# Row normalisation on ScalarE, routing weights carried with the sorted rows, and expert rows added to the residual by accumulating DMAs

### What is the reference?

```python
x = x + xattn(layernorm(x), ctx, ...)
h = layernorm(x)
scores = softmax(h @ gate_w.T)                # 8 experts
topk_w, topk_idx = top_k(scores, 2)
topk_w = topk_w / (topk_w.sum(-1) + 1e-20)
moe = sum over the token's two experts e of topk_w[e] * ((silu(h @ w1e_gate) * (h @ w1e_up)) @ w2e)
shared = (silu(h @ sw1.T) * (h @ sw2.T)) @ sw3.T
out = x + moe + shared
```

### What does the change do?

Three things change. ScalarE writes the normalised rows as x times the inverse deviation plus a shift, and GpSimd computes only the small shift. Each group's two normalised weights are computed when its rows are placed and travel as two more columns of the sorted row; a sorted item picks its weight by three small VectorE operations more and multiplies on its copy out of PSUM. The reading back, multiplying and adding is replaced by 16 DMAs on GpSimd's queue that add rows of `token_y` to `x_sb`, one for each choice and group of four tiles; the second choice of a group waits for its first. Scatters stay at three in a slot, with one slot fewer in the attention phase (21 instead of 24 there, 43 instead of 40 in the second phase).

```diff
-ROW = EMBED + 2
+ROW = EMBED + 2 + TOP_K
-SCATTERED = SCATTERS * (TILES + 5 - SCATTER_SLOT)
+SCATTERED = SCATTERS * (TILES + 4 - SCATTER_SLOT)
...
     def place(self, dve, g, ps):
...
+        total, scale = keep.group_col[:, 0], keep.group_col[:, 1]
+        self.then(dve, nc.vector.tensor_tensor(total, keep.top[:, 0], keep.top[:, 1], ALU.add))
+        self.then(dve, nc.vector.tensor_scalar(total, total, 1e-20, None, ALU.add))
+        self.then(dve, nc.vector.reciprocal(scale, total))
+        self.then(dve, nc.vector.tensor_tensor(
+            keep.xn_all[:, tiles, EMBED + 2:], keep.top[:].rearrange("p n t -> p t n"),
+            scale.unsqueeze(2).to_broadcast([P, GROUP_TILES, TOP_K]), ALU.mult))
         nc.vector.tensor_copy(keep.row[:, :, tiles], keep.row_f[:]).then_inc(keep.row_ready, 1)
...
-                nc.gpsimd.tensor_scalar(xn_all[:, p, 0:EMBED], x_sb[:, p, :], mean_var[:, b, 0:1], rstd[:, b:b + 1],
-                                        ALU.subtract, ALU.mult).then_inc(xn_ready, 1)
+                nc.gpsimd.tensor_scalar(shift_by[:, b:b + 1], mean_var[:, b, 0:1], rstd[:, b:b + 1], -1.0,
+                                        ALU.mult, ALU.mult).then_inc(shift_ready, 1)
...
+            def normalise(p):
+                b = p % 2
+                act.wait_ge(shift_ready, p + 1)
...
+                nc.scalar.activation(xn_all[:, p, 0:EMBED], x_sb[:, p, :], ACT.Identity, bias=shift_by[:, b:b + 1],
+                                     scale=rstd[:, b:b + 1]).then_inc(xn_ready, 1)
...
+                if k >= 5:
+                    normalise(k - 5)
                 if b_on:
                     exponentials(k - 2, (2,))
...
-            for t in range(0, TILES, 2):
-                sp.wait_ge(summed, t + 2)
...
+            for g in range(TILES // GROUP):
+                first = ORDER[g * GROUP]
+                sp.wait_ge(returned[g], 16 * TOP_K)
+                sp.dma_start(io.out[first * P:(first + GROUP) * P, :].rearrange("(t p) f -> p t f", p=P),
+                             x_sb[:, first:first + GROUP, :]).then_inc(out_stored, 16)
...
-                pool.dma_start(chosen[:, tiles].rearrange("p t n f -> p t (n f)"),
...
+            def add_choice(g, n):
+                tiles = slice(ORDER[g * GROUP], ORDER[g * GROUP] + GROUP)
+                if n > 0:
+                    pool.wait_ge(returned[g], 16 * n)
+                elif (g + 1) * GROUP > SHARED_FIRST:
+                    pool.wait_ge(y_ready, MAX_TILES + (g + 1) * GROUP)
+                pool.dma_start(x_sb[:, tiles],
+                               io.token_y[0:TOP_K * TOKENS, :].rearrange("(t p n) f -> p t n f", p=P, n=TOP_K)
+                               [:, tiles, n], accum_op=ALU.add).then_inc(returned[g], 16)
+            early = SHARED_FIRST // GROUP
+            for groups in (range(early), range(early, TILES // GROUP)):
+                for n in range(TOP_K):
+                    for g in groups:
+                        add_choice(g, n)
...
+                    for choice, test in enumerate((ALU.is_equal, ALU.not_equal)):
+                        nc.vector.scalar_tensor_tensor(
+                            weight_parts[way][:, choice:choice + 1], x_in[way][:, EMBED + 1:EMBED + 2],
+                            less_eight[:, n:n + 1], x_in[way][:, EMBED + 2 + choice:EMBED + 3 + choice],
+                            test, ALU.mult).then_inc(weight_found, 1)
+                    dve.wait_ge(weight_found, (1 + TOP_K) * (n + 1))
+                    nc.vector.tensor_tensor(weight[way][:], weight_parts[way][:, 0:1], weight_parts[way][:, 1:2],
+                                            ALU.add).then_inc(rows_read, 1)
...
-                    nc.vector.tensor_copy(y_sb[k % WAYS][:], y_ps[b][:, 0:EMBED]).then_inc(y_ready, 1)
+                    dve.wait_ge(rows_read, k - SHARED_FIRST + 1)
+                    nc.vector.tensor_scalar(y_sb[k % WAYS][:], y_ps[b][:, 0:EMBED], weight[k % WAYS][:], None, ALU.mult
+                                            ).then_inc(y_ready, 1)
...
-                        total = nc.vector.scalar_tensor_tensor(
-                            x_sb[:, tile, :], chosen[:, tile, n, :], weight[:, n, tile:tile + 1],
-                            x_sb[:, tile, :], ALU.mult, ALU.add)
```

More of the change, by code:

```diff
@@ L104, in softmax @@
         keep, nc, p = self.keep, self.nc, self.keep.scores
-        tiles = slice(g * GROUP_TILES, (g + 1) * GROUP_TILES)
         dve.wait_ge(keep.exp_done, g + 1)
@@ L109, in softmax @@
         self.then(dve, nc.vector.tensor_tensor(p[:], p[:], self.by_tile(keep.group_col[:, 1]), ALU.mult))
-        self.then(dve, nc.vector.reduce_max(keep.top[:, 0, tiles], p[:], AX.X))
+        self.then(dve, nc.vector.reduce_max(keep.top[:, 0], p[:], AX.X))
     def choose(self, dve, g, n, less_eight):
         keep, nc, p, w = self.keep, self.nc, self.keep.scores, self.keep.work
-        tiles = slice(g * GROUP_TILES, (g + 1) * GROUP_TILES)
-        self.then(dve, nc.vector.tensor_tensor(w[:], p[:], self.by_tile(keep.top[:, n, tiles]), ALU.is_equal))
+        self.then(dve, nc.vector.tensor_tensor(w[:], p[:], self.by_tile(keep.top[:, n]), ALU.is_equal))
         self.then(dve, nc.vector.scalar_tensor_tensor(w[:], w[:], -float(EXPERTS), self.all_tiles(keep.iotas[:, 0]),
@@ L134, in second_choice @@
         keep, nc = self.keep, self.nc
-        tiles = slice(g * GROUP_TILES, (g + 1) * GROUP_TILES)
-        self.then(dve, nc.vector.reduce_max(keep.top[:, 1, tiles], keep.scores[:], AX.X))
+        self.then(dve, nc.vector.reduce_max(keep.top[:, 1], keep.scores[:], AX.X))
         self.choose(dve, g, 1, keep.group_col[:, 0])
@@ L234, in attention_phase @@
         var_eps, rstd = sb("a_var_eps", [P, 2], F32), sb("a_rstd", [P, 2], F32)
+        shift_by = sb("a_shift_by", [P, 2], F32)
         score_ps = [psum(f"score_ps{b}", [P, 512], F32) for b in range(2)]
@@ L309, in attention_phase @@
         eps_ready, rstd_ready, xn_ready = sem("a_eps_ready"), sem("a_rstd_ready"), sem("a_xn_ready")
+        shift_ready = sem("a_shift_ready")
         sorter = Sorter(nc, keep)
@@ L467, in small_keys, with scale_and_shift @@
                                         ).then_inc(k3_ready, 1)
-            def normalise(p):
+            def scale_and_shift(p):
                 b = p % 2
@@ L479, in normalise @@
                 pool.wait_ge(rstd_ready, p + 1)
-                if p == SCRATCH_TILE:
-                    pool.wait_ge(kv_done, CHUNKS)
-                    pool.wait_ge(q_done, HALVES * CHUNKS)
-                nc.gpsimd.tensor_scalar(xn_all[:, p, 0:EMBED], x_sb[:, p, :], mean_var[:, b, 0:1], rstd[:, b:b + 1],
-                                        ALU.subtract, ALU.mult).then_inc(xn_ready, 1)
+                nc.gpsimd.tensor_scalar(shift_by[:, b:b + 1], mean_var[:, b, 0:1], rstd[:, b:b + 1], -1.0,
+                                        ALU.mult, ALU.mult).then_inc(shift_ready, 1)
             nc.gpsimd.memset(minus_half[:], -0.5).then_inc(half_set, 1)
@@ L514, in _ @@
                 if 5 <= k:
-                    normalise(k - 5)
+                    scale_and_shift(k - 5)
                 if k == SCATTER_SLOT - 1:
+                    pool.wait_ge(xn_ready, SCRATCH_TILE + 1)
                     pool.wait_ge(keep.prefetched, 16 * len(keep.prefetch))
                     nc.gpsimd.tensor_copy(xn_all[:, :, EMBED], keep.token_rows[:]).then_inc(keep.tokens_set, 1)
-                if k >= SCATTER_SLOT:
+                if SCATTER_SLOT <= k < TILES + 4:
                     if k == SCATTER_SLOT:
@@ L849, in copy_logits @@
                 nc.scalar.activation(keep.logits[:, g % 2, i:i + 2], logits_ps, ACT.Copy).then_inc(logits_ready, 1)
+            def normalise(p):
+                b = p % 2
+                act.wait_ge(shift_ready, p + 1)
+                if p == SCRATCH_TILE:
+                    act.wait_ge(kv_done, CHUNKS)
+                    act.wait_ge(q_done, HALVES * CHUNKS)
+                nc.scalar.activation(xn_all[:, p, 0:EMBED], x_sb[:, p, :], ACT.Identity, bias=shift_by[:, b:b + 1],
+                                     scale=rstd[:, b:b + 1]).then_inc(xn_ready, 1)
             for i in range(CHUNK_TILES):
@@ L863, in _ @@
                 middle_keys(c)
-            for k in range(TILES + 4):
+            for k in range(TILES + 5):
                 b_on, c_on = 2 <= k <= TILES + 1, 3 <= k <= TILES + 2
@@ L1090, in ffn_phase @@
         shared_down = keep.w_shared[0:INNER_HALF, shared_cols:keep.shared_width].rearrange("p (h n) -> p h n", h=2)
-        chosen = sb("f_chosen", [P, TILES, TOP_K, EMBED], F32)
         LEFT = EXPERTS // 2
-        weight = sb("weight", [P, TOP_K, TILES], F32)
-        weight_sum = sb("weight_sum", [P, 2, TILES], F32)
+        weight_parts = [sb(f"weight_parts{way}", [P, TOP_K], F32) for way in range(WAYS)]
+        weight = [sb(f"weight{way}", [P, 1], F32) for way in range(WAYS)]
         counts = sb("counts", [P, EXPERTS], F32)
@@ L1124, in ffn_phase @@
```

(26 more changed lines are left out.)

### What does the profiler show before the change?

The page is one execution under the profiler, slowest core; times in us unless marked ns, Lnnn a source line. Parts: engine busy times, 40 slices in busy tenths (PEclk is TensorE's granted clock), DMA queues, the critical chain, the costliest instruction groups (busy, mean ns, idle before and its releaser), DMA issues.

```text
span 599.1 us, 11854 instructions
## 1 busy us (share of the span) xinstructions
PE 513.5 (86%) x3244; PEld 350.2 (58%) x3245; DVE 324.4 (54%) x931; ACT 275.6 (46%) x669; POOL 267.9 (45%) x319
## 2 busy tenths in 40 slices
PE   2855799999999999996099969999999999999970
PEld 1423366656656777673056746777777777776750
DVE  2336578888778778986024732333333333333498
ACT  3762467776756665563045323333333333333320
POOL 5773044646554332587677551333333333333400
PEclk9896889999999999999589998999999999999995
DMA  7398977756465542211195432334333443331794
GB/s 267 114 213 262 241 203 186 208 146 187 128 193 148 137 112 62 70 62 71 62 305 180 121 118 70 103 95 105 105 95 100 105 105 96 106 98 62 277 400 165
DMA packets 48494, 88.13 MB, mean 147 GB/s; under 512 B 11682, under 2 KB 38562, under 8 KB 46338
## 3 DMA queue, kind: packets, MB, share of 16 engines
q1 hardware_dynamic: 39789, 61.40, 38.7%
q0 software_dynamic: 8656, 26.16, 11.7%
HBM read 55.61 MB, written 33.37 MB: 149 GB/s over the span
## 4 chain that ended last, share of the span: by engine, by line
PE 40%; DVE 4%; POOL 2%; issue 2%; DMA 1%; ACT 1%; SPq 0%; DVEq 0%; ACTq 0%
PE f_up_ps L1294 15%; PE f_y_ps L1319 14%; PE f_up_ps L1297 5%; PE f_xt_ps L1244 4%; DVE x_sb L1395 3%; POOL sorted_x L180 2%; PE f_at_ps L1306 2%; PE f_at_ps L1307 2%; DMA sorted_x<-xn_all,row 0%; DMA f_x_in<-sorted_x 0%; DVE f_act L1363 0%; ACT f_gated L1337 0%; ACT f_x_t L1330 0%; DVE x_sb L1384 0%; ACT L100 0%
## 5 line engine op out<-in xcount | busy, mean ns | idle before, releaser
L1219 POOL DMA_INDIRECT token_y<-f_y,f_y_rows x71 | 68.1, 959 | 129.8 <-DVE f_y L1381 129.8
L1294 PE MATMUL f_up_ps<-w_up,f_x_t 128*128 x284 | 98.6, 470 | 0.0
L1363 DVE TENSOR_TENSOR f_act<-f_up_ps,f_gated 128x176 f32<-128x176 f32 x103 | 35.1, 341 | 109.8 <-ACT f_gated L1337 109.8
L821 ACT ACTIVATE probs<-shift_ps 128x512 f32<-128x512 f32 x128 | 72.9, 595 | 35.1 <-PE shift_ps L622 34.7
L962 DVE TENSOR_REDUCE row_max<-score_ps 128x8 f32<-128x512 f32 x128 | 84.5, 683 | 7.7 <-PE score_ps L602 7.0
L1344 ACT ACTIVATE f_act_t<-f_at_ps 88x256 f32<-88x256 f32 x103 | 39.0, 379 | 81.2 <-PE f_at_ps L1307 81.2
L1319 PE MATMUL f_y_ps<-w_down,f_act_t 88*128 x284 | 74.6, 385 | 1.8 <-issue 1.2
L180 POOL DMA_INDIRECT sorted_x<-xn_all,row x64 | 62.6, 978 | 23.2 <-issue 18.5
L1337 ACT ACTIVATE f_gated<-f_up_ps 128x176 f32<-128x176 f32 x103 | 32.7, 317 | 86.7 <-PE f_up_ps L1294 60.2
L1294 PEld LDWEIGHTS f_up_ps<-w_up,f_x_t 128*128 128x128 f32 x284 | 48.8, 192 | 17.0 <-issue 0.7
L602 PE MATMUL score_ps<-k_op,q_op 128*128 128x128 bf16 x512 | 45.4, 223 | 10.3 <-DVE v_all L941 8.1
(11 more groups left out here) (164 smaller groups left out, 858.9 us busy)
## 6 DMA issues: line engine op xcount, KB each, us to landing
q_op<-q_dram SPq DMA_DIRECT2D x48, 256.0 KB
f_x_in<-sorted_x SPq DMA_DIRECT2D x71, 129.0 KB, 2.3
f_chosen<-token_y POOLq DMA_DIRECT2D x8, 1024.0 KB, 14.2
q_dram<-w_shared SPq DMA_DIRECT2D x24, 256.0 KB, 4.2
k_op<-k_dram SPq DMA_DIRECT2D x48, 128.0 KB
x_sb<-in_x SPq DMA_DIRECT2D x8, 512.0 KB, 6.8
xn_all<-in_ctx_t SPq DMA_DIRECT2D x8, 512.0 KB, 6.1
out<-x_sb SPq DMA_DIRECT2D x16, 256.0 KB, 2.6
```

Of the source, the lines that this page charges most:

```text
L821: nc.scalar.activation(probs[:, u], shift_ps[u % 2][:], ACT.Exp).then_inc(probs_ready, 1)
L1219: nc.gpsimd.indirect_dma_start(io.token_y, bass.IndirectOffsetOnAxis(ap=y_rows[k % WAYS][:], axis=0), y_sb[k % WAYS][:], None).then_inc(y_ ...
L1294: last = nc.tensor.matmul(up_ps[b][:, 0:2 * INNER], x_t[b][:, h], w_up[:, h, experts[k], :], start=(h == 0), stop=(h == HALVES - 1))
```

### What were the times without the change?

| what | us |
|---|---|
| median of three runs | 602.12 |
| the profiled execution's own time | 601.03 |
| its span, first to last instruction | 599.1 |
| PE (TensorE) busy | 513.5 (86%) |
| DVE (VectorE) busy | 324.4 (54%) |
| ACT (ScalarE) busy | 275.6 (46%) |
| POOL (GpSimd) busy | 267.9 (45%) |

### Faster or slower?

Change in run time: +1.8%.

The changed kernel takes 613.59 us (median of four runs, 613.17 to 614.07) against 603.04 us before (four runs, 601.76 to 604.3). The ratio is 1.0175, with a 95% interval of 1.0148 to 1.0203: slower by about 10.5 us. The profiled execution took 613.37 us, with a span of 611.5 us.

A forecast was written before the change was run, and what follows sets the result against it. GpSimd bounds attention's end, TensorE the sorted stage, DMA the tail. With 5.6 us saved early and adds a third dearer than plain rows, the span ends near 589 to 593, the run about 2 us later: 592 us, between 584 and 611.

The forecast's parts named there:

- GpSimd would leave attention about 6.5 us earlier: End of attention: about 1 us net off each of GpSimd's last three slots, plus 3.6 us of scatters moved to the next phase.
- Four more VectorE operations would give back 0.9 us, leaving 5.6 us at the start of the sorted stage: Before the sorted stage: the last group's extra VectorE operations delay its row numbers about 0.9 us; 5.6 us saved remain.
- The small operations for the weights would fit into VectorE's idle time while TensorE bounds the sorted stage: Sorted stage: bound by TensorE, so the added small VectorE operations should fit into VectorE's idle time.
- TensorE's last product ended near 577.8 before and would end near 574: Tail: TensorE ends near 574, and the last group's chain of add, add and store behind it is done by 586.
- The adds would cost what plain 1 KB rows cost, 45 ns on an engine, or a third more, so that the tail ends by 593: Tail: 8192 added rows take 23 us, stores 13, from about 550; with a third more for adds, span ends 589 to 593.
- The strongest way to the other side, an add at twice the price of a plain row, would end in 611 us: Tail rival: adds also read the destination, 46 and 13 us from 550 end at 609, run 611; slower had chance 0.32.

### Why was the prediction wrong?

The main cause is the price of an adding DMA. While little else was under way, the adds moved 191 GB/s on 16 fully occupied engines; the very same DMAs without the add moved 341, and the kernel with them took 595.6 us instead of 613.59. With the adding DMAs replaced by plain reading back and additions on VectorE, the rest of the change staying, it took 594.98 us. So the adds lose 18.6 us, and the other two parts of the change win about 8.

- *GpSimd would leave attention about 6.5 us earlier.* Right: the next phase started at 293.00 instead of 299.63. Each of GpSimd's last slots shrank from 6.08 to 5.13 us, and the last slot's three scatters moved behind the barrier. With this part alone the kernel took 595.54 us against 603.18 (the kernel before, median of seven runs); its profiled executions show 4.8 of these 7.6 us, and where the rest lies stays open.
- *Four more VectorE operations would give back 0.9 us, leaving 5.6 us at the start of the sorted stage.* Right: TensorE's first sorted item started at 354.34 instead of 359.60, 5.3 us earlier.
- *The small operations for the weights would fit into VectorE's idle time while TensorE bounds the sorted stage.* Right: VectorE went from 17.37 to 26.66 us of 50 and TensorE's 49.8 did not move.
- *TensorE's last product ended near 577.8 before and would end near 574.* Misread, and without weight for the outcome: 577.8 is the end of the last up-projection. TensorE's last product, a down-projection, ended at 580.6 in the kernel before and at 575.7 in the changed one.
- *The adds would cost what plain 1 KB rows cost, 45 ns on an engine, or a third more, so that the tail ends by 593.* This is the step that failed. (With a third more on the adds its own sum, 550 and 30.7 and 13, gives 593.7, just above the 589 to 593 that it names.) At 191 GB/s, an add of 1 KB takes 86 ns of an engine (16 times 1024 B over 191 GB/s), nearly twice the 45 ns of a plain row of the stores. The 8.39 MB of adds then need 44 us instead of the 23 reckoned, and seven of the eight stores, 3.67 MB, another 10 us on the same engines: 54 us, of the 57 that lay between the first add's issue at 551.0 and the last store's at 607.8. The span ended at 611.5.
- *The strongest way to the other side, an add at twice the price of a plain row, would end in 611 us.* That is what happened, within 3 us, at a price of 86 ns against 45. The price of the adds had been read from rows that do not add, and no row of the trace before had an add in it; so the doubled price deserved at least the same weight as the plain one.

Why an add costs double is not seen in any trace, since the records count each row once: the 9.31 MB on the software queue from 530 on are 8.39 of adds and 0.92 of the last expert rows written to `token_y`. The Trainium skill, page "DMA: Bandwidth & Descriptors", section "Rules for kernel authors", says that an accumulating DMA reads its destination and writes it later. A price that goes by the byte, as measured (191 GB/s in rows of 1 KB, 202 in rows of 2 KB, against 341 without the add), fits such a second reading; no run here shows that it is the cause.

A second reason made the hope smaller from the start: with copies in place of the adds the kernel took 595.6 us, no better than with plain reading back and VectorE's additions (594.98). From TensorE's last product to the end of the span it was 16.0 us with VectorE's additions and the last store (575.7 to 591.7), and 16.3 us with the chain of first row, second row and store that replaces them, each waiting for the one before to land (577.8 to 594.1).

### What carries over to other kernels?

An elementwise addition that moves from an engine into a DMA is paid on the 16 DMA engines, here at about half the rate of a plain copy; where these engines are already full in that stretch (share 1.0 here, while reading back), moving it there can cost more than it saves, as it did here. Price an operation by rows that do the same operation; where the trace has none, time that DMA by itself before building on it. And look at the parts of a mixed change one by one: this one held a gain of 8 us that a loss of 18.6 us in another part hid.

### What did the hardware show that was not expected?

- GpSimd needs longer to issue an adding DMA than a plain one of the same 512 rows of 1 KB: 1.28 us against 0.75 for the copy.
- Plain rows that lie apart in DRAM went in packets of 3.6 KB on average, adds of the same rows in packets of about 1 KB; yet packets of 1.9 KB made the adds only 6% faster, and plain stores in packets of 1 KB took 46 ns each where the adds beside them took 97 by their records.
